# Weight quantisation spread in single steps over the cross-attention tiles of a fused perceiver layer

### What is the reference?

```python
# cross attention (q = layernorm(x), 16 heads of 128, keys' latents of 128)
kv_c = kv @ W_kvc
q_c = q @ W_dq
scores = (q_nope . k_nope + rope(q_rope) . rope(k_rope)) * scale
good = (k_ids <= qs) & (k_ids >= qs - LOOKBACK)
attn = softmax(where(good, scores, NEG))
out = (attn . v) @ W_o
# feed-forward: each row of each weight is quantised by its own largest entry
w_scale = max(abs(Wr), axis=1, keepdims=True) / 448
qw = fp8(Wr / w_scale)
y = (qx * scale_x) @ (qw * w_scale).T * scale
```

### What does the change do?

The quantisation is cut into single steps: a top, a round (the first pass) and an out (the second pass) are steps of their own, and QSTEPS says how many are taken at each of eleven places of a tile. Places 0 to 3 stand on VectorE after each of the four rounds of copies at the tile's start (place 0 ahead of the layer norm), 4 and 5 after its two qa copies, 6 to 9 inside the four softmax quarters, between the subtraction and the wait for the exponential, and 10 after the softmax. Step 0 is the top of piece 0; then each piece p has three: top of p + 1, round of p, out of p. Tile 0 takes six steps and none after the qa copies, tiles 1 and 2 take 13, five of them at place 10, tile 3 takes 14. ScalarE does its part of a piece at the matching place (`qtops`), among them between its ct copies and after each exponential, and at places 9 and 10 ahead of its pt copies. GpSimd issues the gather of the piece that follows in the same buffer after an out; in its queue places 0 to 3 stand ahead of the rotary additions, 4 and 5 behind them, 6 to 10 behind the four multiplications of the softmax.

There are three buffers wr and wst in place of two, so three gathers are issued at the start, and a load waits for the out of three pieces before. wb is gone: out writes over wm, of which there are two, and ScalarE's magnitude waits for the store of two pieces before. On TensorE the four groups of kn transposes stand ahead of all scores, after qT; their copies stand ahead of the softmax on VectorE and ahead of the exponentials on ScalarE. On SyncE a load of w_down is issued behind the store of three pieces before.

```diff
-QUANT = [[(0, 1), (1, 1), (2, 1)], [(3, 1), (4, 1), (5, 2)], [(7, 1), (8, 1), (9, 2)], [(11, 1), (12, 1), (13, 3)]]
+QSTEPS = [[1, 1, 1, 1, 1, 1, 0, 0, 0, 0, 0]] + [[1, 1, 1, 0, 1, 1, 1, 1, 1, 0, 5]] * 2 + [[1, 1, 1, 0, 1, 1, 1, 1, 1, 0, 6]]
...
+def qsteps(ti, place):
+    first = sum(map(sum, QSTEPS[:ti])) + sum(QSTEPS[ti][:place])
+    return range(first, first + QSTEPS[ti][place])
+
+def qtops(ti, place):
+    return [(j + 2) // 3 for j in qsteps(ti, place) if (j == 0 or j % 3 == 1) and (j + 2) // 3 < NPC]
...
-        wr = [m.put(f"wr{i}", [P, FI]) for i in range(2)]
-        wm, wb = m.put("wm", [P, FI], BF16), m.put("wb", [P, FI], BF16)
+        wr = [m.put(f"wr{i}", [P, FI]) for i in range(3)]
+        wm = [m.put(f"wm{i}", [P, FI], BF16) for i in range(2)]
...
             for n in range(4):
+                ps = take(("kn", ti, n))
+                for i in range(4):
+                    g = 4 * n + i
+                    ins = T.transpose(ps.t[0:GK, i * P:(i + 1) * P], kc[:, g * GK:(g + 1) * GK], ident[:])
+                ins.then_inc(ps.done[0], 1)
+            for n in range(4):
                 T.wait_ge(*at["qa", ti, n].read)
                 T.wait_ge(*at["qT", ti, n].read)
...
+                if m % 3 == 2 and m > 2:
+                    act_quant(qtops(ti, m // 3 - 1))
             copy_out(hT[:], at["hT", ti], at["hT", ti].t[:])
...
-            act_quant(*QUANT[ti][0])
...
+            act_quant(qtops(ti, 2) + qtops(ti, 3))
+            for n in (0, 2):
+                ps = at["qa", ti, n]
+                copy_out(by_hq(qa, 4 * n, 4), ps, ps.t[:].rearrange("p (h q) -> p h q", h=4))
+            act_quant(qtops(ti, 4))
...
+            act_quant(qtops(ti, 5))
             for n in range(4):
                 A.wait_ge(*at["sc", ti, n].read)
                 A.activation(pr[n][:], pr[n][:], ACT.Exp, scale=XSCALE).then_inc(s_exp, 1)
...
+                if n:
+                    act_quant(qtops(ti, 5 + n))
+            act_quant(qtops(ti, 9) + qtops(ti, 10))
             for n in range(4):
                 ps = at["pT", ti, n]
...
+        def act_quant(pieces):
+            for p in pieces:
                 segs, e = (2, 2 * D) if p < NB else (1, FI)
...
+                if p >= 2:
+                    A.wait_ge(put_wb[p % 2], 16 * (p // 2))
                 A.wait_ge(act.sem, act.n)
+                A.activation(wm[p % 2][:, 0:e], w[:, 0:e], ACT.Abs, scale=2.0 ** 20).then_inc(s_wmag, 1)
...
-            dve_quant(*QUANT[ti][0])
+                dve_quant(ti, s)
...
-            dve_quant(*QUANT[ti][1])
+                    dve_quant(ti, 4 + n // 2)
...
+            for n in (1, 3):
+                ps = at["kn", ti, n]
+                copy_in(kn[0:GK, n * 512:(n + 1) * 512], ps, ps.t[0:GK, :])
...
+                dve_quant(ti, 6 + n)
                 V.wait_ge(s_exp, 4 * ti + n + 1)
...
-            dve_quant(*QUANT[ti][2])
+            dve_quant(ti, 10)
...
+        def dve_piece_round(p):
+            e = 2 * D if p < NB else FI
+            w, x = wr[p % 3][:, 0:e], wm[p % 2][:, 0:e]
+            V.wait_ge(s_wmag, p + 1)
+            V.scalar_tensor_tensor(w, x, 1.5 * 2.0 ** 14, w, ALU.max, ALU.add).then_inc(s_wadd, 1)
+
         def dve_piece_out(p):
...
+            V.wait_ge(s_wadd, p + 1)
+            V.scalar_tensor_tensor(x, x, 1.5 * 2.0 ** 14, w, ALU.max, ALU.subtract).then_inc(s_wout, 1)
+
+        def dve_quant(ti, place):
+            for j in qsteps(ti, place):
+                if j == 0:
+                    dve_piece_top(0)
+                elif j % 3 == 1 and (j + 2) // 3 < NPC:
+                    dve_piece_top((j + 2) // 3)
+                elif j % 3 == 2:
+                    dve_piece_round((j - 1) // 3)
+                elif j % 3 == 0:
+                    dve_piece_out((j - 1) // 3)
...
-            pool_quant(*QUANT[ti][0])
+            for place in range(4):
+                pool_quant(ti, place)
...
+            pool_quant(ti, 4)
+            pool_quant(ti, 5)
...
+            for place in range(6, 11):
+                pool_quant(ti, place)
...
+        def pool_quant(ti, place):
+            for j in qsteps(ti, place):
+                if j and j % 3 == 0 and j // 3 + 2 < NB:
+                    pool_rows(j // 3 + 2)
...
             pool_rows(1)
+            pool_rows(2)
...
-            if NB <= p + 2 < NPC:
-                sp_down(p + 2)
+            if NB <= p + 3 < NPC:
+                sp_down(p + 3)
```

More of the change, by code:

```diff
@@ L134, in build @@
         wsc = m.put("wsc", [P, 2 * NB + D // P])
-        wst = [m.put(f"wst{i}", [P, 6]) for i in range(2)]
+        wst = [m.put(f"wst{i}", [P, 6]) for i in range(3)]
         at_rows = m.at
@@ L229, in build @@
         ld_w = [{n: sem(f"s_ld_{n}{s}") for n in ("uq_lo", "uq_hi", "uk", "uv", "wo")} for s in range(2)]
-        ld_wr, ld_wd = [sem(f"s_ld_wr{i}") for i in range(2)], [sem(f"s_ld_wd{i}") for i in range(2)]
-        put_wb, put_sc = sem("s_put_wb"), sem("s_put_sc")
+        ld_wr, ld_wd = [sem(f"s_ld_wr{i}") for i in range(3)], [sem(f"s_ld_wd{i}") for i in range(3)]
+        put_wb, put_sc = [sem(f"s_put_wb{i}") for i in range(2)], sem("s_put_sc")
         stored = [sem(f"s_stored{u}") for u in range(TU)]
@@ L238, in build @@
         s_px, s_tri = sem("s_px"), sem("s_tri")
-        s_wtop, s_wmag, s_wout, s_wsc = sem("s_wtop"), sem("s_wmag"), sem("s_wout"), sem("s_wsc")
+        s_wtop, s_wmag, s_wadd, s_wout, s_wsc = (sem(n) for n in ("s_wtop", "s_wmag", "s_wadd", "s_wout", "s_wsc"))
         s_xtop, s_xscaled, s_xmagic, s_xadded, s_xq = (
@@ L378, in pe_cross @@
                          for i, g in enumerate(range(4 * n, 4 * n + 4))]).then_inc(ps.done[0], 1)
[L379 to L383, removed]
             if ti:
@@ L571, in act_cross @@
             A.activation(qc[0:QHI, P:2 * P], pq.t[0:QHI, P:2 * P], ACT.Copy).then_inc(pq.read[0], 1)
-            act_quant(*QUANT[ti][0])
[L573 to L578, removed]
+            act_quant(qtops(ti, 2) + qtops(ti, 3))
[3 more added lines that the diff above has]
+            act_quant(qtops(ti, 4))
+            for n in (0, 2):
+                ps = at["qT", ti, n]
+                copy_out(by_hq(qr, 4 * n, 4), ps, ps.t[:].rearrange("p (h q) -> p h q", h=4))
+            if ti == 0:
+                A.wait_ge(s_zero, 1)
+            for n in (0, 2):
+                ps = at["kn", ti, n]
+                copy_out(kn[0:GK, n * 512:(n + 1) * 512], ps, ps.t[0:GK, :])
+            act_quant(qtops(ti, 5))
             for n in range(4):
@@ L1099, in pool_cross @@
                 G.tensor_tensor(pv, pv, sm[n][:, 8:12].unsqueeze(2).to_broadcast([P, 4, GK]), ALU.mult).then_inc(s_prob, 1)
-            pool_quant(*QUANT[ti][2])
+            for place in range(6, 11):
+                pool_quant(ti, place)
         def pool_rows(p):
-            if p >= NB:
-                return
-            if p >= 2:
-                G.wait_ge(s_wout, p - 1)
+            if p >= 3:
+                G.wait_ge(s_wout, p - 2)
             else:
                 G.wait_ge(ld["di"], 16)
-            G.indirect_dma_start(wr[p % 2][:, 0:2 * D], None, a["w_gu"],
-                                 bass.IndirectOffsetOnAxis(ap=di[:, p:p + 1], axis=0)).then_inc(ld_wr[p % 2], 16)
-        def pool_quant(first, count):
-            for k in range(first, first + count):
-                if k:
-                    pool_rows(k + 1)
+            G.indirect_dma_start(wr[p % 3][:, 0:2 * D], None, a["w_gu"],
+                                 bass.IndirectOffsetOnAxis(ap=di[:, p:p + 1], axis=0)).then_inc(ld_wr[p % 3], 16)
+        def pool_quant(ti, place):
+            for j in qsteps(ti, place):
+                if j and j % 3 == 0 and j // 3 + 2 < NB:
+                    pool_rows(j // 3 + 2)
         def pool_project(b, t):
@@ L1246, in sync_program @@
             sp_piece(14)
-            SP.wait_ge(put_wb, 16 * NPC)
+            for i in range(2):
+                SP.wait_ge(put_wb[i], 16 * ((NPC + 1 - i) // 2))
             SP.dma_start(wq[:].rearrange("p (k n) -> p k n", k=DC), a["Wq"].rearrange("(k p) n -> p k n", p=P)).then_inc(ld["wq"], 16)
```

36 lines of the change are left out of this document (11 added, 25 removed).

### What does the profiler show before the change?

How to read it: one execution, slowest core, us unless ns; L and a number is a source line. 1 busy time by engine, 2 the same in 40 slices (tenths; PEclk the granted TensorE clock), 3 DMA queues, 4 the chain that set the end, 5 groups by cost and what they waited for, 6 DMA issues and landing times.

```text
span 630.2 us, 6542 instructions
## 1 busy us (share of the span) xinstructions
PE 489.1 (78%) x2420; PEld 338.3 (54%) x2420; DVE 310.4 (49%) x623; ACT 180.2 (29%) x299; POOL 148.1 (23%) x146
## 2 busy tenths in 40 slices
PE   2899868696999969996969799997999965241805
PEld 1456557666967767765947355663456722110402
DVE  1344465466464657557563143121332225976594
ACT  1122341434133332433140011620016303511522
POOL 3003222123120412011200032520324203342540
PEclk9999998799899979998888799998999996756757
DMA  7783610161032311114167485000000000000000
GB/s 255 265 276 108 227 51 1 51 225 63 1 101 112 126 51 50 63 64 145 57 225 158 78 160 151 1 0 1 0 0 1 2 0 1 0 1 33 1 0 34
DMA packets 41999, 49.48 MB, mean 79 GB/s; under 512 B 24624, under 2 KB 29360, under 8 KB 41456
## 3 DMA queue, kind: packets, MB, share of 16 engines
q1 hardware_dynamic: 39232, 31.50, 17.4%
q0 software_dynamic: 2736, 17.56, 8.0%
HBM read 39.34 MB, written 5.39 MB: 71 GB/s over the span
## 4 chain that ended last, share of the span: by engine, by line
PE 60%; DVE 21%; ACT 6%; issue 6%; POOL 3%; DMA 2%; SPq 1%; DVEq 0%; ACTq 0%; POOLq 0%
PE ps L260 47%; PE psO L260 4%; DVE wst L857 2%; DVE g L886 2%; DVE wr L870 2%; DMA wo<-in_W_o 2%; PE ps L296 2%; PE ps L269 2%; DVE t L975 2%; ACT wr L603 2%; ACT wm L605 1%; DVE qr L712 1%; PE ps L432 1%; PE ps L382 1%; DVE t L965 1%
## 5 line engine op out<-in xcount | busy, mean ns | idle before, releaser
L260 PE MATMUL psO<-vo,oc 128*128 128x512 f32 x128 | 56.1, 596 | 0.9 <-DVE oc L712 0.9
L260 PEld LDWEIGHTS psO<-vo,oc 128*128 128x128 f32 x128 | 37.4, 295 | 17.2 <-issue 1.1
L517 PE MATMUL ps<-identb,tq 128*128 128x128 bf16 x44 | 4.9, 257 | 38.2 <-DVE tq L1033 38.2
L1099 POOL TENSOR_TENSOR pr<-pr,sm 128x288 f32<-128x288 f32 x16 | 17.0, 1062 | 74.5 <-DVE sm L832 74.5
L260 PE MATMUL ps<-wq,hT 128*128 128x512 f32 x64 | 33.0, 675 | 1.4 <-ACT hT L548 1.4
L260 PE MATMUL ps<-ct,wkvc 128*128 128x384 f32 x96 | 33.0, 487 | 1.1 <-DVE ct L712 1.1
L603 ACT ACTIVATE wr<-wr,wst 128x512 f32<-128x512 f32 (+1 forms) x26 | 20.5, 830 | 44.6 <-DVE wst L862 44.6
L260 PE MATMUL ps<-kc,qa 128*128 128x96 f32 x128 | 32.6, 343 | 0.0
L260 PE MATMUL ps<-msk,eg 128*128 128x96 bf16 x64 | 14.7, 229 | 21.8 <-DVE qr L712 21.8
L1064 POOL TENSOR_TENSOR st<-st,half 128x1 f32<-128x1 f32 x12 | 6.7, 555 | 103.1 <-DVE st L721 102.9
L260 PE MATMUL ps<-pt,kn 128*128 128x128 f32 x128 | 20.0, 309 | 12.9 <-ACT pt L548 12.9
(11 more groups left out here) (183 smaller groups left out, 1110.5 us busy)
## 6 DMA issues: line engine op xcount, KB each, us to landing
wo<-in_W_o SPq DMA_DIRECT2D x4, 1024.0 KB, 9.3
q_rows<-wb SPq DMA_DIRECT2D x11, 256.0 KB, 2.0
wr<-in_w_down SPq DMA_DIRECT2D x4, 704.0 KB, 4.5
wao<-in_Wo SPq DMA_DIRECT2D x1, 2048.0 KB, 9.7
wq<-in_Wq SPq DMA_DIRECT2D x1, 2048.0 KB, 9.0
q_down<-wb SPq DMA_DIRECT2D x4, 352.0 KB, 2.6
uq_lo<-in_W_uq SPq DMA_DIRECT2D x4, 256.0 KB, 4.1
uk<-in_W_uk SPq DMA_DIRECT2D x4, 256.0 KB, 4.2
```

Of the source, the lines that this page charges most:

```text
L260: ins = T.matmul(o, l, rh, start=n == 0, stop=n == len(terms) - 1)
L517: ins = T.transpose(pb[:, s * P:(s + 1) * P], w["tq"][i][:, s * P:(s + 1) * P], identb[:])
L1099: G.tensor_tensor(pv, pv, sm[n][:, 8:12].unsqueeze(2).to_broadcast([P, 4, GK]), ALU.mult).then_inc(s_prob, 1)
```

### What were the times without the change?

| | |
|---|---|
| time of the kernel, three runs | 631.01, 634.16 (median), 635.0 us |
| the profiled execution | 631.56 us, its span 630.2 us |
| TensorE busy | 489.1 us, 78% of the span |
| VectorE, ScalarE, GpSimd busy | 310.4, 180.2, 148.1 us |
| cross tiles 0 to 3 start, tile 3's outputs end | 56.66, 122.36, 191.88, 260.80, 337.07 us |
| mean granted clock of TensorE | 0.892 |

### What happened to the run time?

Run time went down by 5.0%.

The changed kernel takes 601.39 us (median of 4 runs, 600.64 to 603.28), the kernel before 633.63 on the same chip (4 runs, 631.01 to 635.0): ratio 0.950, 95% interval 0.946 to 0.954. The forecast was 602.0.

The account below looks back on a forecast made before the run. TensorE, with waits for qr and pt paid again in clock, was taken as the bound; tiles 10.0 + 6.8 - 0.6 + 14.7 = 30.9 us off 631.56 gave 600.7, with half of 2.6 added 602; range 593 to 617.

Parts of the forecast that it names:

- Before the scores: Between the last qa copy and kr one step stays; gains 2.7, 2.4, 2.7, 3.4 us, about 1 us of hole open.
- The clock in the scores: Scores run at full clock without transposes between them, 8.5 us instead of 13.0: gain 4.5 in each of four tiles.
- Tile 0's front: Top of piece 0 delays the layer norm: second key latents start 4.7 us later, plus 2.5 for the clock; loss 7.2.
- ends before the power is wanted: Tile 0's front: GpSimd's third gather was taken to be over before the layer norm needs GpSimd's power.
- Tile 0's tail: From tile 0's scores to the next tile: 5.9 us instead of 15.9, gain 10.0.
- Tile 1's outputs: Outputs start 24.7 us after the scores' start, hole 1.3 against 1.51 before: nothing gained or lost.
- Tile 2's loss: Late gather for piece 10 and steps behind it: output hole 6.8 us, 2.1 for clock; loss 7.4 (6.7 to 9).
- Tile 3: After the scores: the 4.79 us hole before the outputs and 2.1 of clock go, gain 6.8.
- the forecast said 0.1 and 0.6: Step between the qa copies waits for GpSimd's rotary add: about 0.1 us in tile 1, 0.6 in tile 3.
- the clock held in the scores: Rival: clock stays at 1.2 GHz in the scores, giving back 4 x 2.4 us: 612; chance 0.12.
- both losses came: Rival: piece 0's or piece 10's rows land before they are wanted: 595 without one loss, 587 without both; chance 0.10.
- tiles 1 and 3 did not wait as tile 2 does: Rival: tile 1's and tile 3's outputs wait like tile 2's, two more losses of 7.4: 617; chance 0.09.

Follow-up runs that it names:

- run 1: Changed kernel with the kn transposes and their copies put back between the score quarters, single steps and buffers kept: 619.59 us, ratio 0.979.
- run 2: Kernel before with only the kn transposes and their copies moved ahead of the scores, quantisation in lumps and two buffers kept: 614.73 us, ratio 0.970.
- run 5: Changed kernel with 48 unread identity transposes inside the hole before tile 0's second key latents, written to a free output projection bank: 600.45 us, ratio 0.946.
- run 3: Changed kernel with tile 0's steps moved back one place, none ahead of the layer norm: 596.46 us, ratio 0.941.
- Run 9: Changed kernel with ScalarE copying tile 0's first pt block before the fourth Exp: 601.52 us, ratio 0.951.
- run 6: Changed kernel with GpSimd's steps of places 6 to 9 each right behind its softmax quarter's multiplication, not behind all four: 593.72 us, ratio 0.937.
- run 7: Changed kernel with tile 2's last step, the top of piece 11, taken as the first of tile 3: 598.37 us, ratio 0.943.
- run 4: Changed kernel with 48 unread identity transposes written to the bank of tile 0's second key latents, so they ran behind the hole: 607.97 us, ratio 0.959.

### Why was the prediction right?

- **Before the scores**: right in place and size. From qr's start to the scores it takes 16.89 us in tile 0, not 19.80: 2.9 gained, 2.7 forecast; the other tiles gain 2.4, 2.8 and 3.2, forecast 2.4, 2.7 and 3.4. The holes are 0.58 to 1.34 us, "about 1" forecast.
- **The clock in the scores**: right, with the cause shown by runs 1 and 2. 4.5 us a tile were forecast, 4.0 to 4.7 measured. That the transposes there would be enough with the lumps left in place (run 2) I had not seen: I had counted the wait as one, and they cut it.
- **Tile 0's front**: the second key latents start at 69.20 us, the time that was forecast. The clock's part, 2.5, was 3.06 between the starts of the key latents and of qr (12.40 against 9.34 us), just outside the bounds of nothing to 3; run 5, which keeps the clock up, takes all of it back between these two starts. That the third gather "ends before the power is wanted" holds only because the top's wait hides it: without that, run 3, it costs 1.3.
- **Tile 0's tail**: the term of the sum that was mis-sized, 10.0 where 8.9 came. I counted the last softmax as lying beside other work, and it does; but ScalarE's first pt copy stands behind the Exp of it, and the outputs behind that copy. Run 9 shows it: with the copy ahead of that Exp the tail is 6.07 us, forecast 5.9.
- **Tile 1's outputs**: hole 1.40, forecast 1.3, in part by luck. Reckoned from the scores' start, the gather is issued at 14.4 us, not 15.7, and lands in 5.61 us, not 4.4 (the softmax ends at 12.6, not 13.3, and the last multiplication takes 1.56 us, not 2.15); the outputs start at 24.76, forecast 24.7.
- **Tile 2's loss**: right, by the chain named. The issue came earlier again (224.08 - 209.57 = 14.5), the landing took 5.39; from there to the outputs it is 9.52 us, forecast 9.5. The hole is 6.08 where 6.8 stood, the clock costs 1.7 where 2.1 stood, and 6.3 are lost, not 7.4, just under the lower bound of 6.7. Runs 6 and 7 close it from both sides, by an earlier gather and by less work behind it.
- **Tile 3**: the hole of 4.79 us is 0.34, as forecast; 6.4 us are gained behind the scores, forecast 6.8. Its wide round beside GpSimd's rotary add, and the out beside it in tile 1, stretch. VectorE's and GpSimd's timelines of the changed kernel (tile 1, tile 3, and the add of tile 1):

```profile
137.97 2.78 DVE L898 SCALAR_TENSOR_TENSOR wm<-wm,wr 128x1024 bf16<-128x1024 bf16 x1
...
269.51 3.16 DVE L892 SCALAR_TENSOR_TENSOR wr<-wm,wr 128x1408 f32<-128x1408 bf16 x1
```

```profile
137.30 2.37 POOL L1111 TENSOR_TENSOR qn<-ra,rb 128x1024 f32<-128x1024 f32 x1 [1.56 <-DVE rb L755]
```

  They take 2.78 and 3.16 us where 1.22 and 1.62 are usual. The out ends at 140.75, 1.08 us after the add's end at 139.67, nearly as if it had begun only there. The Trainium skill (SBUF — State Buffer, "Who interferes with whom") says that the two exclude each other for a whole instruction, and these rows agree with it. The price is small because VectorE waits there for TensorE's last qa anyway: the copy of it starts 10.88 us after qr's start on TensorE in tile 1 and 11.26 in tile 3, against 10.85 in both tiles of the kernel before. That is 0.03 and 0.4 us; the forecast said 0.1 and 0.6.
- **The rivals**: the clock held in the scores, both losses came, tiles 1 and 3 did not wait as tile 2 does.

### What carries over to other kernels?

Price a wait of TensorE twice, for its own length and for the clock of the work behind it: here independent work put into the wait (sixteen transposes that were due anyway) was worth more than shortening it (4.0 to 4.7 us a tile against 2.9 to 3.5, run 2). When steps are spread over a pipeline, walk each engine's queue in program order and ask of every item what the item behind it waits for: the losses taken back here were each an instruction standing behind one that it didn't need (a layer norm behind a top, a gather behind a multiplication, a copy behind an Exp), and moving such items gave 17 us more. Where totals move by some us from run to run, settle a single edit by the stretch that it touches.

### What did the runs show of the hardware that was not expected?

Holes that differ by little had opposite effects on TensorE's clock. It stayed at 1.00 after holes of up to 1.75 us, two of them 2 us apart included (1.75 and 1.37, run 2), and after 2.40 us in run 3; it fell after 2.31 to 3.09 us in run 1, after 2.94 in tile 3 of run 2, and after 5.67 and 6.08 in the changed kernel. Nor does it fall at a fixed moment. In tile 1 of run 1 the scores run at 1.00 for 1.2 us before it falls, in tile 3 they start at 0.50. The plainest case is a wait of 3.35 us (3.36 in run 2) that every kernel here has, between the last output projection and four transposes of the self attention. TensorE's timelines of the changed kernel and of run 7:

```profile
325.87 1.09 PE L302 MATMUL ps<-ident,hN 128*128 128x128 f32 x4 [3.35 <-DVE hN L744]
```

```profile
323.48 0.63 PE L302 MATMUL ps<-ident,hN 128*128 128x128 f32 x4 [3.35 <-DVE hN L744]
```

The same four transposes behind the same wait take 1.09 us at 0.50 in the one and 0.63 at 1.00 in the other, where the clock is at 0.50 only in the work behind them and a further wait of 0.75 us. So the length of the hole and the work around it don't decide alone; these runs don't settle what else does. In run 4 transposes alone brought the clock back up, from 0.50 to 0.95 in the windows given there.

Gathers of the same shape landed in 5.39 and 5.61 us behind the scores, against a median of 4.4 before the change. In tile 1 the issue itself took 1.79 us, not 0.94, and a store of a finished piece and a second gather were issued before it had landed; how much each of these adds is not shown.
